# Norm, second mix and norm by batch among the last steps of the wide attention; early scaling; last group in two parts

## The diff under test

The norm, second mix and norm behind the wide attention become `Between`, whose steps per batch are interleaved by hand with the last two units of the wide attention and with the first two tiles of the local layers. Its sigmoid is made as exp(-ln(1 + exp(-g))), its square of the key moves from GpSimd to VectorE. The output projection of the last unit but one writes another PSUM bank. The weights of local layer 0 are loaded when the last weighing is done, those of layer 1 later; the rotary tables of layer 1 and the offsets of the FFN are made inside slots. In each slot of the local layers VectorE runs `scale` before `sum_squares`. The last group leaves the slots and is handled in two parts of 384 and 128 columns, with its shift inside two accumulating matmuls in place of the DMA; the last batch is stored in two pieces. The PSUM banks of the local layers are dealt out anew.

```diff
-LA_QK, LA_V, LA_S, LA_PT, LA_O = 0, 2, 3, 5, 7
+LA_QK, LA_V, LA_S, LA_PT, LA_O = 2, 4, 0, 5, 7
...
 class T5Attention:
...
         def weigh(u, half):
             if half == 0:
-                if u >= 1:
+                if u == self.UNITS - 1:
+                    pe.wait_ge(self.ot_made, u)
+                elif u >= 1:
                     pe.wait_ge(self.added, u)
...
-        for u in range(-2, self.UNITS + 1):
+        for u in range(-2, self.UNITS - 1):
...
+        last, bt = self.UNITS - 1, self.between
+        weigh(last - 1, 0)
+        bt.norm3.centre(pe, 0)
+        weigh(last - 1, 1)
+        bt.norm3.vary(pe, 0)
+        bt.norm3.centre(pe, 1)
+        project_out(last - 1, T5_S + 3)
+        weigh(last, 0)
+        bt.norm3.vary(pe, 1)
+        bt.norm3.centre(pe, 2)
+        weigh(last, 1)
+        bt.norm3.vary(pe, 2)
+        project_out(last)
+        bt.project(pe, 0)
+        bt.norm3.centre(pe, 3)
+        bt.project(pe, 1)
+        bt.value(pe, 0)
+        bt.norm3.vary(pe, 3)
+        bt.value(pe, 1)
+        bt.project(pe, 2)
+        bt.norm4.centre(pe, 0)
+        bt.value(pe, 2)
+        bt.norm4.vary(pe, 0)
+        bt.project(pe, 3)
+        bt.norm4.centre(pe, 1)
+        bt.value(pe, 3)
+        bt.norm4.vary(pe, 1)
...
+class Between:
+    def gate(self, act, b):
+        act.wait_ge(self.projected, 2 * b + 1)
+        self.k.nc.scalar.activation(self.e[:, b, :], self.k.ps[:, self.MIX[b][0], :], ACT.Exp, scale=-1.0).then_inc(self.gated, 1)
+    def add_one(self, pool, b):
+        pool.wait_ge(self.gated, b + 1)
+        self.k.nc.gpsimd.tensor_scalar(self.e[:, b, :], self.e[:, b, :], 1.0, LOG_LIMIT, ALU.add, ALU.min).then_inc(self.plus_one, 1)
+    def open(self, act, b):
+        nc.scalar.activation(self.e[:, b, :], self.e[:, b, :], ACT.Ln).then_inc(self.logged, 1)
+        act.wait_ge(self.logged, b + 1)
+        nc.scalar.activation(self.e[:, b, :], self.e[:, b, :], ACT.Exp, scale=-1.0).then_inc(self.opened, 1)
...
 class LocalLayers:
-        for g in range(self.GROUPS):
+        for g in range(self.GROUPS - 1):
...
-    SLOTS = ALL + LATE + 5
+    SLOTS = ALL + LATE + 1
...
+        bt = self.between
+        project_qk(0)
+        bt.norm4.centre(pe, 2)
+        pe.wait_ge(bt.gated, B)
+        project_v(0)
+        bt.norm4.centre(pe, 3)
+        bt.norm4.vary(pe, 2)
+        project_qk(1)
+        bt.norm4.vary(pe, 3)
+        project_v(1)
         pe.wait_ge(*self.ready(B - 1))
-        project_qk(0)
-        project_v(0)
-        project_qk(1)
-        project_v(1)
-        w.pe(pe)
         turn_qk(0)
         score(0)
...
             if early is not None:
                 project_out(early)
+            if early == NT - 1:
+                w.offsets(pe)
...
+        def t_centre(p):
...
+            nc.tensor.matmul(centred[p], self.halves[:, 0, :], self.z[:, b, cols], start=True, stop=False)
+            nc.tensor.matmul(centred[p][:, first - cols.start:], self.halves[:, 1, :], self.z[:, b, first - 1:cols.stop - 1],
+                             start=False, stop=True).then_inc(self.centred, 1)
...
+        t_centre(0)
+        project_out(self.ALL - 1)
+        t_vary(0)
+        t_centre(1)
+        for c in range(HB):
+            t_up_gate(0, c)
+        t_vary(1)
+        for c in range(HB):
+            t_up_gate(1, c)
+        for c in range(HB):
+            t_up_value(1, c)
+        for c in range(HB):
+            t_up_value(0, c)
+        t_down(0)
+        t_down(1)
...
     def dve(self, dve):
+        bt = self.between
+        w.make_tables(dve, 0)
+        rotate_cos(0)
+        rotate_sin(0)
+        sum_squares(0)
+        bt.norm4.scale(dve, 2)
+        bt.norm4.scale(dve, 3)
         dve.wait_ge(*self.ready(B - 1))
...
-            if ahead is not None:
-                sum_squares(ahead)
             if norm is not None:
                 scale(norm)
             if first is not None:
                 self.gru.before.scale(dve, first)
+            if ahead is not None:
+                sum_squares(ahead)
```

More of the change, by code:

```diff
@@ L186, in __init__ @@
         self.blend = k.carve(2, 2, T)
-    def base(self, count):
-        return self.use * count
     def is_done(self, b):
-        return self.done, self.base(B) + b + 1
+        return self.done, b + 1
     def act(self, act):
@@ L235, in value @@
         def value(b):
-            pe.wait_ge(self.squared, self.base(B) + b + 1)
+            pe.wait_ge(self.squared, b + 1)
             if b < 2:
@@ L417, in pool @@
                 nc.gpsimd.tensor_tensor(e, e, scale, ALU.mult).then_inc(self.normed, 1)
+        for b in range(B):
+            self.between.add_one(pool, b)
     def pe(self, pe):
         k, nc, ps = self.k, self.k.nc, self.k.ps
-        OUT, Q, K, V = (ps[:, T5_W + j, :] for j in range(4))
+        Q, K, V = (ps[:, T5_W + j, :] for j in range(1, 4))
         pe.wait_ge(*self.ready(B - 1))
@@ L567, in act @@
                 exp(r + 1, 3)
+        last, bt = self.UNITS - 1, self.between
+        bt.norm3.square(act, 0)
+        copy_out(last - 1)
+        bt.norm3.invert(act, 0)
+        bt.norm3.square(act, 1)
+        bt.shift(act, 0)
+        bt.norm3.invert(act, 1)
+        bt.norm3.square(act, 2)
+        bt.shift(act, 1)
+        copy_out(last)
+        bt.norm3.invert(act, 2)
+        bt.gate(act, 0)
+        bt.relu(act, 0)
+        bt.norm3.square(act, 3)
+        bt.shift(act, 2)
+        bt.gate(act, 1)
+        bt.relu(act, 1)
+        bt.open(act, 0)
+        bt.norm3.invert(act, 3)
+        bt.open(act, 1)
+        bt.shift(act, 3)
+        bt.gate(act, 2)
+        bt.relu(act, 2)
+        bt.norm4.square(act, 0)
+        bt.open(act, 2)
+        bt.norm4.invert(act, 0)
+        bt.gate(act, 3)
+        bt.relu(act, 3)
+        bt.norm4.square(act, 1)
+        bt.open(act, 3)
+        bt.norm4.invert(act, 1)
     def dve(self, dve):
@@ L601, in add_out @@
             xb = k.x[:, u // PAIRS, :]
-            nc.vector.tensor_tensor(xb, ps[:, T5_W, :], xb, ALU.add).then_inc(self.added, 1)
-        for u in range(-1, self.UNITS + 1):
+            nc.vector.tensor_tensor(xb, ps[:, bank, :], xb, ALU.add).then_inc(self.added, 1)
+        for u in range(-1, self.UNITS - 1):
             scores, r = u + 1 < self.UNITS, 2 * (u + 1)
@@ L625, in dve @@
                 invert_sums(r + 1, 1)
+        last, bt = self.UNITS - 1, self.between
+        turn(2 * last + 1, 1)
+        bt.norm3.scale(dve, 0)
+        add_out(last - 1, T5_S + 3)
+        bt.blend_in(dve, 0)
+        bt.norm3.scale(dve, 1)
+        bt.blend_in(dve, 1)
+        bt.norm3.scale(dve, 2)
+        add_out(last)
+        bt.square_key(dve, 0)
+        bt.blend_in(dve, 2)
+        bt.square_key(dve, 1)
+        bt.add_value(dve, 0)
+        bt.norm3.scale(dve, 3)
+        bt.add_value(dve, 1)
@@ new lines, in dve, with __init__, centre, vary @@
+        bt.blend_in(dve, 3)
+        bt.square_key(dve, 2)
+        bt.norm4.scale(dve, 0)
+        bt.add_value(dve, 2)
+        bt.square_key(dve, 3)
+        bt.norm4.scale(dve, 1)
+        bt.add_value(dve, 3)
+class BatchNorm:
+    def __init__(self, k, name, banks, sq, rstd, free, second={}):
+        self.k, self.banks, self.sq, self.rstd, self.free, self.second = k, banks, sq, rstd, free, second
+        self.centred, self.squared, self.varied, self.logged, self.rstd_made, self.ready = (
+            k.sem(f"{name}_{n}") for n in ("centred", "squared", "varied", "logged", "rstd_made", "ready"))
+    def centre(self, pe, b):
+        k, nc = self.k, self.k.nc
+        for wait in self.free[b]:
+            pe.wait_ge(*wait)
+        nc.tensor.matmul(k.ps[:, self.banks[b], :], k.centre, k.x[:, b, :], start=True, stop=True).then_inc(self.centred, 1)
+    def vary(self, pe, b):
+        k, nc = self.k, self.k.nc
+        pe.wait_ge(self.squared, b + 1)
+        if b in self.second:
+            pe.wait_ge(*self.second[b])
+        nc.tensor.matmul(k.ps[:, self.banks[b] + 1, :], k.average, self.sq[:, b, :], start=True, stop=True).then_inc(self.varied, 1)
+    def square(self, act, b):
+        act.wait_ge(self.centred, b + 1)
+        self.k.nc.scalar.activation(self.sq[:, b, :], self.k.ps[:, self.banks[b], :], ACT.Square).then_inc(self.squared, 1)
+    def invert(self, act, b):
+        rstd = self.rstd[:, b, :]
+        act.wait_ge(self.varied, b + 1)
+        self.k.nc.scalar.activation(rstd, self.k.ps[:, self.banks[b] + 1, :], ACT.Ln, bias=LN_EPS).then_inc(self.logged, 1)
+        act.wait_ge(self.logged, b + 1)
+        self.k.nc.scalar.activation(rstd, rstd, ACT.Exp, scale=-0.5).then_inc(self.rstd_made, 1)
+    def scale(self, dve, b):
+        k, nc = self.k, self.k.nc
+        dve.wait_ge(self.rstd_made, b + 1)
+        nc.vector.tensor_tensor(k.y[:, b, 1:PADT], k.ps[:, self.banks[b], :], self.rstd[:, b, :], ALU.mult).then_inc(self.ready, 1)
@@ L644, in __init__, with load, load_scales, offsets @@
```

(147 more changed lines are left out.)

183 lines of the change are left out of this document (147 added, 36 removed).

## The computation

```python
x = x + 0.5 * mix(norm(x))          # channel mix, first use
x = x + wide_attention(norm(x))     # 16 heads of 64, 512 x 512 scores, relative bias
x = x + 0.5 * mix(norm(x))          # channel mix, second use
x = x + 0.5 * local(norm(x))        # two layers: window attention + gated FFN
x = x + gru(norm(x))
x = x + 0.5 * local(norm(x))        # the same two layers

def mix(x):                         # x_prev: x one token back
    r = sigmoid((mu_r * x + (1 - mu_r) * x_prev) @ W_r.T)
    k = (mu_k * x + (1 - mu_k) * x_prev) @ W_k.T
    return r * (square(relu(k)) @ W_v.T)

def local_layer(x):
    q, k, v = split(shift_token(x) @ wqkv)   # second half of the channels one token back
    q, k = rotary_xpos(l2norm(q) * qs, l2norm(k) * ks)
    x = x + local_attention(q, k, v) @ wo    # 8 heads, windows of 64, one window back
    h = layernorm(shift_token(x)) * lg + lb
    a, g = split(h @ w1 + b1)
    return x + (a * gelu(g)) @ w2 + b2
```

## Baseline

| what | value |
|---|---|
| median of 3 runs | 1261.88 us |
| the profiled execution | 1262.71 us, span 1260.9 us |
| TensorE (PE) busy | 1156.2 us, 92% |
| VectorE (DVE) busy | 902.7 us, 72% |
| ScalarE (ACT) busy | 888.1 us, 70% |
| GpSimd (POOL) busy | 603.1 us, 48% |

### Profiler output for the unedited kernel

How to read it: one execution, slowest core, us unless ns; L and a number is a source line. 1 busy time by engine, 2 the same in 40 slices (tenths; PEclk the granted TensorE clock), 3 DMA queues, 4 the chain that set the end, 5 groups by cost and what they waited for, 6 DMA issues and landing times.

```text
span 1260.9 us, 39843 instructions
## 1 busy us (share of the span) xinstructions
PE 1156.2 (92%) x15724; PEld 696.1 (55%) x15724; DVE 902.7 (72%) x2407; ACT 888.1 (70%) x2383; POOL 603.1 (48%) x396
## 2 busy tenths in 40 slices
PE   5899999999999977799999999988998899999996
PEld 1355555555555542476666666554555565666562
DVE  2598877988887845687777777767776777777652
ACT  4666656666666637488877887777868778877872
POOL 0265655665655621465554564434343445654540
PEclk8999999999999989799999999999999999999998
DMA  5622221222222213211111111011110111121101
GB/s 160 242 61 70 73 59 53 78 61 71 72 60 62 69 28 121 51 31 31 39 39 27 39 40 30 19 30 27 30 38 18 39 26 39 39 45 22 30 22 42
DMA packets 35657, 67.24 MB, mean 53 GB/s; under 512 B 6752, under 2 KB 8032, under 8 KB 35472
## 3 DMA queue, kind: packets, MB, share of 16 engines
q1 hardware_dynamic: 35472, 64.69, 19.5%
HBM read 15.32 MB, written 1.11 MB: 13 GB/s over the span
## 4 chain that ended last, share of the span: by engine, by line
PE 73%; ACT 8%; DVE 7%; issue 5%; DMA 4%; SPq 2%; POOL 1%; DVEq 0%; ACTq 0%; POOLq 0%
PE ps L481 11%; PE ps L462 9%; PE ps L1153 7%; PE ps L1083 5%; PE ps L1116 4%; PE ps L1024 4%; PE ps L1055 4%; PE ps L1034 4%; PE ps L1095 3%; PE ps L1025 3%; PE ps L1123 3%; PE ps L1159 3%; ACT arena L1264 3%; DMA arena<-arena 2%; PE ps L489 2%
## 5 line engine op out<-in xcount | busy, mean ns | idle before, releaser
L417 POOL TENSOR_TENSOR arena<-arena 128x1024 f32<-128x1024 f32 x128 | 241.3, 1895 | 174.2 <-DVE arena L595 174.2
L538 ACT ACTIVATE arena<-arena 128x512 f32<-128x512 f32 x256 | 182.5, 714 | 136.1 <-DVE arena L581 136.1
L982 POOL TENSOR_TENSOR arena<-arena 128x1024 f32<-128x1024 f32 x64 | 121.5, 1898 | 249.0 <-DVE arena L1399 249.0
L1264 ACT ACTIVATE arena<-arena 128x128 f32<-128x128 f32 x512 | 198.2, 390 | 44.8 <-DVE arena L1391 44.5
L581 DVE CUSTOM_DVE_ANT_0 arena<-ps,arena 128x512 f32<-128x512 f32 x256 | 164.4, 688 | 45.5 <-PE ps L462 42.7
L1391 DVE CUSTOM_DVE_ANT_0 arena<-ps,near,arena 128x128 f32<-128x128 f32 x512 | 144.5, 346 | 53.3 <-PE ps L1083 53.3
L481 PEld LDWEIGHTS ps<-arena 32*64 32x64 f32 x8192 | 121.8, 131 | 74.2 <-issue 45.3
L481 PE MATMUL ps<-arena 32*64 32x128 f32 x8192 | 139.6, 276 | 20.4 <-issue 15.7
L591 DVE STREAM_TRANSPOSE arena<-arena 128x1024 f32<-128x1024 f32 x128 | 156.7, 1232 | 2.3 <-POOL arena L417 2.0
L989 POOL TENSOR_TENSOR arena<-arena 128x1024 f32<-128x1024 f32 x64 | 151.0, 2359 | 0.6 <-PE ps L1055 0.6
L462 PE MATMUL ps<-arena 64*128 64x512 f32 x512 | 143.3, 642 | 2.4 <-DVE arena L581 0.8
(11 more groups left out here) (128 smaller groups left out, 2065.6 us busy)
## 6 DMA issues: line engine op xcount, KB each, us to landing
arena<-arena SPq DMA_DIRECT2D x192, 128.0 KB, 2.4
arena<-arena SPq DMA_DIRECT2D x64, 192.0 KB, 2.5
arena<-rel_rows SPq DMA_DIRECT2D x16, 448.0 KB, 8.9
arena<-arena SPq DMA_DIRECT2D x64, 64.0 KB, 2.1
arena<-y SPq DMA_DIRECT2D x32, 128.0 KB, 2.3
arena<-arena SPq DMA_DIRECT2D x16, 127.8 KB, 2.4
arena<-in_wqkv SPq DMA_DIRECT2D x2, 768.0 KB, 6.7
x<-in_x SPq DMA_DIRECT2D x4, 256.0 KB, 5.0
```

The source lines that it names most:

```text
L417: nc.gpsimd.tensor_tensor(e, e, scale, ALU.mult).then_inc(self.normed, 1)
L538: nc.scalar.activation(self.e[:, r % 3, i, :], self.neg[:, i, :], ACT.Exp, bias=self.nmax[:, i:i + 1], scale=-1.0, accum_out=self.sums[:, ...
L1264: nc.scalar.activation(self.e[:, s, h, :], self.neg[:, h, :], ACT.Exp, bias=self.nmax[:, h:h + 1], scale=-1.0, accum_out=self.sums[:, s, h ...
```

## On the chip

Change in run time: -2.3%.

| | before | after |
|---|---|---|
| median | 1263.31 us (4 runs, 1261.85 to 1266.76) | 1233.27 us (4 runs, 1228.72 to 1237.37) |
| profiled execution, span | 1262.71 us, 1260.9 us | 1233.94 us, 1232.1 us |
| ratio | | 0.9765 (95% interval 0.9735 to 0.9794) |

The account below looks back on a forecast made before the run. The prediction took TensorE to bound the kernel before and after, with no engine full between wide and local attention. Its terms: 1261.9 - 15 - 7 - 4 = 1235.9, say 1236 us, range 1226 to 1248.

Parts of the forecast that it names:

- Between the attentions, net 15 us: Wide attention to first masked local scores: batches 0 to 2 run under the last two units, saving about 15 us net.
- the 2 us of delay: End of wide attention: norm and output matmuls among the last weighings delay the last addition by about 2 us.
- the 2.57 us of offsets: Offset matmuls leave the prologue but return inside a slot that TensorE fills, 2.57 us of chain.
- some 35 us: Last addition of the wide attention to first mask of the local attention: estimated some 35 us instead of 53.
- Early scaling, 4 us: Local layer groups: scaling ahead of the sum of squares lets scores start earlier, 4 us of 8.7 us waited.
- Last group, 7 us: Serial end: three quarters start before the last tile is added, two matmuls replace the DMA, 7 us saved.
- the matmul work itself stays: Last group at the end: matmul work unchanged by the split, within the 7 us counted there.
- The way to slower: Local groups: VectorE idles before a late scale, 4.2 us in 13 groups, 55 us, ending near 1294; slower 0.03.

## Review

### Why the prediction was right, and which terms were off

The main cause of the 28.8 us between the two profiled executions is overlap at places where no engine was full; TensorE's clock rose there with it. The largest part lies between the wide attention and the local layers: from the last transposition of the one to the first score of the other 64.0 us became 48.4 us, 15.6 us less. The slots of the local layers, from there to the last weighing of values, gave 8.2 us and the end behind them 8.5 us; 3.4 us went the other way in the start, which the change leaves alone.

The prediction was 1236 us (1226 to 1248) and the time 1233.27 us, down from 1263.31. Its terms:

- *Between the attentions, net 15 us.* Batches 0 to 2 were to run their norms and mix under the last two units of the wide attention and the first tile of the local layers under the last norm. The forecast's own figures give less than it wrote: 53.3 us down to 35 is 18.3, and less the 2 us of delay and the 2.57 us of offsets that come back in the slots this is 13.7, not 15. The stretch gave 15.6 us. In the slots, from the first to the fifth attention output, 31.13 us became 33.54 us, 2.4 us more, with the offset matmuls now inside, so the net is 13.2 us. The mechanism held: with the norms of batches 0 to 2 kept out of the last units of the wide attention the stretch grew by 9.6 us, with the first two tiles of the local layers kept behind the norm by 10.1 us, with both by 20.5 us. Without either overlap the new steps took 68.9 us, 4.9 more than the old ones; the forecast had nothing for that price, and which of the new steps it is stays open. The forecast also left out the clock: it was granted at 0.85 in this stretch before, at 0.96 after and at 0.85 again with both overlaps taken out, where practically the same matmuls kept TensorE busy for 48.5 us instead of 39.2. How much of the 20.5 us that is was not separated. The path of "some 35 us" from the last addition to the first mask was 38.4 us. The "about 2 us" by which the interleaved matmuls were to delay the last addition came to 0.3 us: from the last transposition to that addition 12.65 us became 12.97 us. The added matmuls went into idle time, 13.24 of 20.2 us busy before and 18.35 of 20.6 us after, and the clock there rose from 0.83 to 1.00.

- *Early scaling, 4 us.* VectorE scaling before it sums squares was to let the scores start earlier. This term was mis-sized. The trace before had 8.7 us of waits of the scores for the scale in 11 groups, and the forecast counted about half of them without a reason from the profile. With the sum of squares put ahead of the scale again the slots took 712.3 us and not 704.1, 8.2 us, and exactly 8.7 us of that wait returned. TensorE is busy for 675 of these 704 us, so nearly all of a wait of its own is paid.

- *Last group, 7 us.* The last group was to gain by running in two parts without the DMA, with the same matmul work. It gave 8.5 us; with the group whole again the end grew by 8.4 us. The step "the matmul work itself stays" missed something: the work stayed, its time did not. The up projections of the whole group took 7.55 us, those of the split group 5.91 us; the granted clock at the end was 0.79 in the mean before, 1.00 after. With the group whole and five matmuls more in the waits the clock was 0.98, the up projections took 5.43 us and the end 23.6 us instead of 27.1. So 3.5 us of this term are clock, which the forecast did not have, and 4.9 are the shift by DMA and the waits of a serial group, for which it had 7.

- *The way to slower* was that VectorE would idle 4.2 us in each group in front of an early scale, the mean of three waits of 12.6 us in all. Of these 12.6 us, 8.7 stood in the last group, whose steps follow one another with nothing between them; in the slots it was 3.9 us in two groups of 15. After the change it was 2.8 us in two of 15: in the other 13 the reciprocal root was done before VectorE came to the scale. So the 55 us of this rival were priced from a wait that belongs to the serial end.

That the total came within 3 us is in part luck. The net between the attentions was over-sized by 1.8 us, early scaling under-sized by 4.2 and the last group by 1.5, there as a sum of two errors of opposite sign. The start ran 3.4 us longer, and the slots of the trace before held some 2.4 us of a lower clock behind two short waits, which hide the price of the offsets: with the sum first again, and the offsets inside, the slots were as long as before.

In the serial last group the clock fell to 0.50 behind a wait of 3.35 us for the DMA and stayed there into the up projections; with TensorE given matmuls in that wait and the next it read 0.98 over the whole end. The Trainium skill, "TensorE: Matmul & The Clock Gate", section "What's actually happening", says that the throttled state is the default and that activity releases it. The runs on the last group agree: the same chain had 0.80 of the clock with TensorE idle in its waits and 0.98 with it busy.

### What to carry to other kernels

Where stages over all batches follow one another and the page shows every engine partly idle, run the batches through by themselves: each overlap here, under the stage ahead and under the one behind, was worth 10 us and they added, a part of it perhaps by TensorE's clock. The new steps have a price of their own, here 4.9 us. Where TensorE is full, look for what its own waits name; a reorder on another engine that takes them away is paid nearly in full, here 8.2 of 8.7 us. In a serial end, splitting the work shortens the waits and keeps the clock up as well, so price it with matmuls at full clock.

### What was not expected of the hardware

Five matmuls that nobody needs made the end of the kernel 3.5 us shorter. The pair of passes of a 512-column matmul behind a wait took 2.09 us where the clock stood at 0.50, and 1.14 us where the five matmuls kept it at 1.00.

On GpSimd the addition and clamp with two constants, one input of 128x512, took more time than a product of two inputs of that size. The first line is of the changed kernel, the second of the kernel before; they come from the views of their source lines (shortest, median and longest ns):

```profile
L824 POOL TENSOR_SCALAR arena<-arena x4: 1917/1988/2104, 473.9 to 490.5; 128x512 f32<-128x512 f32 x4
```

```profile
L221 POOL TENSOR_TENSOR arena<-arena x8: 1040/1042/1358, 32.5 to 492.5; 128x512 f32<-128x512 f32 x8
```

The Trainium skill, "GPSIMD Engine Reference", section "Engine selection", says of elementwise work that GpSimd is about twice as slow as VectorE with two inputs and roughly at line rate with one. For two inputs the direction agrees: such a product of the same size took 1042 ns there and 690 ns on VectorE (the squares of the key in the changed kernel). The one-input line does not fit: it took 1.9 times as long as the product, and the measurement decides, as far as the profile's spans on GpSimd, which are rough, go. The one has two operations on each element and the other one; whether that matters was not tried.
